# Thirteen small weight loads behind the normalised rows in the queue, their compositions later on ScalarE and TensorE

### What is the reference?

```python
xn = _layernorm(x, axis=-1)
x = x + _L0_gnn_ref(xn, edge_attr_3, <thirteen 64x64 weights>, edge_index) + _L0_mix_ref(xn[None], ...)[0]
x = x + _L0_ffn_ref(_layernorm(x, axis=-1)[None], ...)[0]

# in _L0_gnn_ref, s0, s1 = the rows of xn at src; r = edge_vector / its length; sh1 = SQ3 * r
s0, s1 = _lin(x0[src], x1[src], ls0, ls1)
h0, h1 = _lin(*_fctp(s0, s1, sh1, t1_00, t1_11, t1_01, t1_10), lh0, lh1)
act = softmax(concat([leaky_relu(h0) @ lsc * INV_MUL, 0], axis=-1))
agg = segment_sum(act * concat(_fctp(h0, h1, sh1, t2_00, t2_11, t2_01, t2_10)), dst)
# in _L0_mix_ref, for each head: kv = k^T v / N, k and v the heads of xn normalised, out = q kv
```

### Which lines change?

The thirteen loads of the small weights are issued after the five writes of the normalised rows instead of before them. On TensorE the first two transposes of these weights stand behind the tables of the destinations instead of ahead of them. On ScalarE the copies between the compositions stand behind the squares of the second block, the deviation of the second block and the squares of the third stand between the third and the fourth copy, and the last copy comes ahead of the third deviation.

```diff
--- before.py
+++ after.py
@@ -467,8 +467,6 @@
                 sp.dma_start(raw[64:full, :], rows[64:full]).then_inc(raw_loaded, 16)
                 sp.dma_start(raw[full:G, 0:LAST * c], dram[full * w:full * w + LAST * c].rearrange("(p e) -> p e", p=1)) \
                     .then_inc(raw_loaded, 16)
-            for k, w in enumerate(names):
-                sp.dma_start(wsm[:, k, :], t["L0_gnn_" + w]).then_inc(w_loaded, 16)
 
             def write_xn(j0, j1):
                 sp.dma_start(xn_rows[0:112, j0:j1, :], xn_sb[0:112, j0:j1, :]).then_inc(xn_written, 16)
@@ -479,6 +477,8 @@
                 else:
                     sp.wait_ge(xn_ready, b - ACT_NB + 1)
                 write_xn(b * JB, (b + 1) * JB)
+            for k, w in enumerate(names):
+                sp.dma_start(wsm[:, k, :], t["L0_gnn_" + w]).then_inc(w_loaded, 16)
             with nc.allow_non_contiguous_dma(reason="256 elements"):
                 for col, w in ((kw_col, "kln_weight"), (kb_col, "kln_bias")):
                     sp.dma_start(col[:, :], t["L0_mix_" + w].rearrange("h a c -> (h a c)").rearrange("(c p) -> p c", p=128)) \
@@ -727,15 +727,15 @@
             tables((ps2[:, 1, 512:1024], attr_cols, 3, 0), (ps3[:, 0, :], attr_cols, 3, 1), (ps3[:, 1, :], attr_cols, 3, 2))
             pe.wait_ge(edge_rows_ready, 1)
             tables((ps2[:, 1, 0:512], src_f[:, :], 1, 0))
+            pe.wait_ge(edge_rows_ready, 2)
+            tables((ps2[:, 0, 0:512], dst_f[:, :], 1, 0), (ps2[:, 0, 512:1024], loc_f[:, :], 1, 0))
+            pe.transpose(ps1[0:1, 1, 0:G], dlow[:, 0:1], ident[0:G, 0:G])
+            pe.transpose(ps1[0:1, 1, 128:128 + G], dspread[:, 0:1], ident[0:G, 0:G]).then_inc(spread_col, 1)
             pe.wait_ge(w_loaded, 16 * len(names))
             pe.wait_ge(consts_ready, 10)
             pw = ps1[:, 0, :]
             pe.transpose(pw[0:M, 0:M], W["lin_src_w1"], ident[0:M, 0:M])
             pe.transpose(pw[0:M, M:128], W["lin_src_w0"], ident[0:M, 0:M]).then_inc(w_mm, 1)
-            pe.wait_ge(edge_rows_ready, 2)
-            tables((ps2[:, 0, 0:512], dst_f[:, :], 1, 0), (ps2[:, 0, 512:1024], loc_f[:, :], 1, 0))
-            pe.transpose(ps1[0:1, 1, 0:G], dlow[:, 0:1], ident[0:G, 0:G])
-            pe.transpose(ps1[0:1, 1, 128:128 + G], dspread[:, 0:1], ident[0:G, 0:G]).then_inc(spread_col, 1)
             pe.wait_ge(w_copied, 1)
             for k, (a, b) in enumerate((("tp1_w11", "tp1_w00"), ("tp1_w10", "tp1_w01"))):
                 o = 128 + 128 * k
@@ -1171,23 +1171,25 @@
                 act.activation(agg[:, k, :], zero[:, 0:1].to_broadcast([128, NW]), ACT.Copy).then_inc(agg_zeroed, 1)
 
             squares(0)
-            pw = ps1[:, 0, :]
-            act.wait_ge(w_mm, 1)
-            act.activation(lin_t[:, :], pw[0:M, 0:128], ACT.Copy).then_inc(w_copied, 1)
             act.wait_ge(edge_len_steps, 1)
             act.activation(edge_len[:, 1, :], edge_len[:, 0, :], ACT.Sqrt).then_inc(edge_len_steps, 1)
             take_cols(edge_dst[:, :], ps2[:, 0, 0:512], 5)
             take_cols(edge_loc[:, :], ps2[:, 0, 512:1024], 6)
+            deviation(0)
+            squares(1)
+            pw = ps1[:, 0, :]
+            act.wait_ge(w_mm, 1)
+            act.activation(lin_t[:, :], pw[0:M, 0:128], ACT.Copy).then_inc(w_copied, 1)
             act.wait_ge(w_mm, 2)
             act.activation(tp_t[:, :, :].rearrange("p a b -> p (a b)"), pw[0:M, 128:384], ACT.Copy,
                            scale=c_tp * c_lin * c_lin).then_inc(w_copied, 1)
-            deviation(0)
-            squares(1)
             act.wait_ge(w_mm, 3)
             act.activation(w_f[:, M:128], pw[:, 0:M], ACT.Copy)
             act.activation(ba_t[:, :], pw[0:M, 128:256], ACT.Copy)
             act.activation(d_t[:, 0:M], pw[0:M, 256:320], ACT.Copy)
             act.activation(c_t[:, M:128], pw[0:M, 320:384], ACT.Copy).then_inc(w_copied, 1)
+            deviation(1)
+            squares(2)
             act.wait_ge(w_mm, 4)
             act.activation(w_f[:, 0:M], pw[:, 0:M], ACT.Copy, scale=c_tp)
             act.activation(w_q[:, :], pw[:, M:128], ACT.Copy, scale=c_tp * SQ3)
@@ -1197,9 +1199,7 @@
 
             act.activation(w_sc[0:M, 0, 0:M], wsm[:, len(names) - 1, :], ACT.Copy, scale=c_lin)
             act.activation(w_sc[M:128, 1, 0:M], wsm[:, len(names) - 1, :], ACT.Copy, scale=c_lin).then_inc(w_copied, 1)
-            deviation(1)
             act.wait_ge(w_mm, 5)
-            squares(2)
             act.activation(w_up[:, :], ps1[:, 0, 256:384], ACT.Copy).then_inc(w_copied, 1)
             deviation(2)
             squares(3)
```

### What does the profiler show before the change?

The page is one execution under the profiler, slowest core; times in us unless marked ns, Lnnn a source line. Parts: engine busy times, 40 slices in busy tenths (PEclk is TensorE's granted clock), DMA queues, the critical chain, the costliest instruction groups (busy, mean ns, idle before and its releaser), DMA issues.

```text
span 1109.8 us, 25884 instructions
## 1 busy us (share of the span) xinstructions
PE 1043.8 (94%) x8051; PEld 994.4 (90%) x8052; DVE 763.5 (69%) x1950; ACT 634.4 (57%) x1995; POOL 648.5 (58%) x730
## 2 busy tenths in 40 slices
PE   1669999999999999999999989999999999999996
PEld 1559999999999999999999977999999999999995
DVE  7989999999999999999996777333333333333331
ACT  4367556555555555555555767656555566555561
POOL 6776777777777777777751315344444444444442
PEclk9998999999999999999999998999999999999998
DMA  9333333333333333333330344872222222222221
GB/s 248 107 95 91 110 109 109 105 112 108 111 112 109 113 110 108 112 113 105 105 87 2 112 137 195 281 232 43 33 34 37 38 37 34 34 37 38 38 33 19
DMA packets 46215, 105.17 MB, mean 95 GB/s; under 512 B 13585, under 2 KB 24386, under 8 KB 43985
## 3 DMA queue, kind: packets, MB, share of 16 engines
q0 software_dynamic: 30720, 69.24, 25.7%
q1 hardware_dynamic: 15428, 35.09, 9.9%
q10 hardware_dynamic: 26, 0.33, 0.1%
HBM read 87.68 MB, written 16.94 MB: 94 GB/s over the span
## 4 chain that ended last, share of the span: by engine, by line
PE 42%; DVE 16%; issue 13%; POOL 11%; ACT 9%; DMA 4%; DVEq 3%; POOLq 0%; SPq 0%; ACTq 0%
PE ps L1061 18%; PE ps L1075 17%; POOL xg L593 11%; ACT e L1243 6%; DMA xg<-xn_rows,idx_st 4%; DVEq L1698 3%; DVE prod L1586 2%; DVE agg L1705 2%; DVE neg_top L1605 2%; PE ps L935 1%; ACT agg L1171 1%; PE ps L1045 1%; DVE hot L1613 1%; PE ps L931 1%; DVE xg L1594 1%
## 5 line engine op out<-in xcount | busy, mean ns | idle before, releaser
L593 POOL DMA_INDIRECT xg<-xn_rows,idx_st x416 | 412.1, 991 | 134.0 <-issue 123.4
L881 PE MATMUL ps<-sel,xg 128*128 128x120 f32 x2496 | 300.0, 277 | 0.5 <-DVE sel L1687 0.3
L881 PEld LDWEIGHTS ps<-sel,xg 128*128 128x128 f32 x2496 | 287.9, 192 | 6.5 <-DVE sel L1687 5.9
L1432 ACT ACTIVATE ht_sb<-ps,b_cur 128x128 f32<-128x128 f32 x448 | 128.1, 369 | 170.2 <-PE ps L1061 170.2
L1243 ACT ACTIVATE e<-ps,neg_top 128x65 f32<-128x65 f32 x416 | 125.4, 317 | 156.6 <-DVE neg_top L1605 156.5
L1061 PEld LDWEIGHTS ps<-xst,w_st 128*128 128x128 f32 x1792 | 209.5, 192 | 4.5 <-issue 1.7
L1061 PE MATMUL ps<-xst,w_st 128*128 128x128 f32 x1792 | 209.9, 276 | 1.1 <-ACT ht_sb L1432 1.1
L695 POOL DMA_INDIRECT out<-y_sb,put_st x56 | 108.9, 1945 | 161.8 <-DVE y_sb L2049 148.5
L1075 PE MATMUL ps<-w_sb,ht_sb 128*128 x880 | 198.9, 379 | 0.0
L1075 PEld LDWEIGHTS ps<-w_sb,ht_sb 128*128 128x128 f32 x880 | 163.6, 191 | 19.9
L2046 DVE TENSOR_TENSOR y_sb<-ps,b_bc 128x256 f32<-128x256 f32 x55 | 23.4, 425 | 177.0 <-PE ps L1075 173.8
(11 more groups left out here) (310 smaller groups left out, 1396.8 us busy)
## 6 DMA issues: line engine op xcount, KB each, us to landing
w_sb<-in_L_ffn_W SPq DMA_DIRECT2D x16, 1024.0 KB, 6.9
xg<-xn_rows,idx_st POOLq DMA_INDIRECT x416, 2.8
x_sb<-in_x SPq DMA_DIRECT2D x5, 560.0 KB
xn_rows<-xn_sb SPq DMA_DIRECT2D x5, 560.0 KB
xn_t<-xn_rows SPq DMA_DIRECT2D x25, 112.0 KB
expert_in_rows<-xf_sb SPq DMA_DIRECT2D x12, 224.0 KB
out<-x_sb SPq DMA_DIRECT2D x12, 224.0 KB
b_bc<-in_L_ffn_b SPq DMA_DIRECT2D x1, 1024.0 KB, 4.9
```

What stands on the lines that cost most here:

```text
L593: pool.indirect_dma_start(xg[:, s, tt, M:M + D], None, xn_dram, bass.IndirectOffsetOnAxis(ap=idx_st[:, s, tt:tt + 1], axis=0)).then_inc(ma ...
L881: mm = pe.matmul(ps3[:, s, col:col + n], xg[:, r, tt, lhs0:lhs0 + 128], sel[:, s, lo:lo + n], start=(tt == 0), stop=(tt == TG - 1))
L1432: ins = act.activation(ht_sb[:, o % 2, c, :], h_of(c), ACT.Gelu, bias=b1_cur[:, o % 2, c:c + 1])
```

### What were the times without the change?

| | before |
|---|---|
| median of three runs | 1112.12 us (1111.82 to 1112.92) |
| the profiled execution's time | 1111.5 us |
| its span in the trace | 1109.8 us |
| TensorE matmul busy | 1043.8 us (94%) |
| VectorE busy | 763.5 us (69%) |
| GpSimd busy | 648.5 us (58%) |
| ScalarE busy | 634.4 us (57%) |
| chain that ended last, shares of the span | PE 42%, DVE 16%, issue 13%, POOL 11%, ACT 9%, DMA 4% |

### What did the forecast say?

VectorE was taken to hold the opening and GpSimd the loop after it; weights 5 us later, about 3 us regained and a VectorE wait of 0 to 0.5 us summed to +0.2 us: 1112.3 us, range 1110.5 to 1114.3 us.

### Faster or slower?

Run time stayed within half a per cent, up by 0.45%.

| | before | after |
|---|---|---|
| median | 1112.12 us | 1117.4 us |
| ratio to before | | 1.0045, 95% interval 1.0034 to 1.0055 |
| the profiled execution's span | 1109.8 us | 1114.9 us |
| first head products on TensorE | 44.06 us | 49.88 us |
| first products of the edge loop | 64.29 us | 68.44 us |

The change made the kernel slower by 0.45%, 5.3 us in the medians.

The account below looks back on a forecast made before the run.

Parts of the forecast that it names:

- VectorE's work holds the opening with hardly a gap: Opening: VectorE's work follows on itself with hardly a gap from 23.8 us to the edge loop's first products at 64.4 us.
- The end moves with the moment at which GpSimd goes on after the full ring: Edge loop: GpSimd waits 4.86 us for a ring buffer, then gathers almost without a wait from 94.74 to 575 us.
- The writes of the normalised rows land sooner without the loads ahead of them: Sync queue: 208 KB fewer ahead of the writes; the first gather can start up to 3 us earlier, without reaching the end.
- The weights are there at about 35 us, after thirteen issues in 7.6 us and a landing of 3.1 us: Sync queue: issues begin at 24.2 us, end near 32 us; compositions then begin 5 us later than 30.76 us.
- About 3 us come back because ScalarE's copies no longer stand among other work: Compositions: copies no longer among edge roots and squares, about 3 us back; head products at about 46 instead of 44.06 us.
- VectorE waits 0 to 0.5 us for hx: Opening: head products end near 50 us, VectorE wants hx's first part at 49.41 us, the second 0.7 us later.
- The way to slower: Weights' landing again 9.3 us: compositions end near 51 us, VectorE waits some 4.5 us, about 1116.6 us; slower given 0.13.

### Why was the prediction wrong?

The main cause: the thirteen small weights, which TensorE used from 25.07 us on before, were there only at 40.07 us. The head products stand behind all composition steps in TensorE's list, so they began at 49.88 us instead of 44.06 us. VectorE, which holds the opening, waited 4.34 us for the two parts of hx that these products release, and the opening grew by 4.15 us. With the weights still at 39.58 us, but the last two composition steps moved behind head products, the kernel took 1111.53 us, 0.9997 of before; with the loads alone put back in front it took 1112.24 us, 0.9997 of before. Together the two show it. The prediction had this mechanism; the term that failed is the time to issue the loads, 13.91 us where it had 7.6 us.

- *VectorE's work holds the opening with hardly a gap.* Right in the main: its busy time there is 55.10 us before and 55.16 us after. But in the kernel before the chain of waits also goes over TensorE's head products for 5.49 us (56.89 to 62.38 us), and VectorE waited 0.52 and 0.35 us for them there.
- *The end moves with the moment at which GpSimd goes on after the full ring.* Right. That moment moved by 4.01 us and the median by 5.3 us, with an interval of the ratio of 0.34 to 0.55%, that is 3.8 to 6.1 us.
- *The writes of the normalised rows land sooner without the loads ahead of them.* Wrong, and it did no harm. The last packet of the sync queue's five writes ended at 33.40 us, where it was at 32.04 us before, and the first gather started at 34.02 us instead of 32.67 us. (Executions differ here: with the loads put back in front the last packet ended at 33.80 us.) In the kernel before, the last packet of the loads had ended at 21.66 us, ahead of the issue of the last write at 23.8 us. What that write shared the DMA engines with was ScalarE's write of the last 13 partitions, issued at 24.08 us. The lines are those of its queue in the 12 us from 24 us on, before and after, in packets, MB and share of the 16 engines' time: the same packets took more of it.

```profile
q10 hardware_dynamic: 26, 0.33, 13.7%
```

```profile
q10 hardware_dynamic: 26, 0.33, 23.0%
```

- *The weights are there at about 35 us, after thirteen issues in 7.6 us and a landing of 3.1 us.* This is the step that failed. The landing was even shorter (2.04 us for the last load). The issuing took 13.91 us, from 24.68 to 38.59 us: 1.76 us for the first, 4.40 us for the second, 1.27 us for the third, 0.60 us each for the others. So the weights came at 40.07 us and not at 35 us. The 7.6 us, from 9.99 us to 17.62 us, were also those of twelve loads; all thirteen took 8.14 us in the kernel before, from the first row of its sync queue's loads on:

```profile
9.48 1.11 SPq L471 DMA_DIRECT2D wsm<-in_L_gnn_lin_src_w  x2
```

The hold was to be seen before the change: the two small DMAs that stood in the same place behind the writes took 1.55 and 3.51 us to issue in the kernel before, where the timeline of the sync queue has them so:

```profile
24.27 1.55 SPq L484 DMA_DIRECT2D kw_col<-in_L_mix_kln_weight  x1
...
25.86 3.51 SPq L484 DMA_DIRECT2D kb_col<-in_L_mix_kln_bias  x1
```

The same two took 0.59 and 0.47 us in the changed kernel, where they stand behind the loads. The estimate took the cost of an issue from the place that the loads left and not from the place to which they went. With ScalarE's write of the last 13 partitions cut into five DMAs the second issue took 1.81 us, the weights came at 37.06 us and the kernel took 1114.08 us; so a part of the hold is that write, and the rest is open. The Trainium skill's page "DMA: Bandwidth & Descriptors", section "Issuing engines are not separate DMA queues", says that the time to initiate a DMA is usually small relative to the DMA itself. This trace does not agree for such small loads: the last one took 0.60 us to issue, of 2.04 us from issue to landing, and the thirteen issues took 13.91 us in all.
- *About 3 us come back because ScalarE's copies no longer stand among other work.* Right in size, and about half of it for another reason. From ScalarE's first copy to the first head products it was 13.30 us before (30.76 to 44.06) and 9.35 us after (40.53 to 49.88), 3.95 us less. But the last composition on TensorE, the row below of before and then of after, ended at 42.05 and at 49.79 us, so the compositions themselves took 2.03 us less (11.29 and 9.26 us). The other 1.92 us were there because TensorE, done with the compositions before, had waited 1.71 us for VectorE to fill hx. That this made up for a saving that was smaller than forecast is luck.

```profile
41.42 0.63 PE L758 MATMUL ps<-w_v,rep 64*128 64x64 f32 x2
```

```profile
49.16 0.63 PE L758 MATMUL ps<-w_v,rep 64*128 64x64 f32 x2
```

- *VectorE waits 0 to 0.5 us for hx.* The sum was right in its form and had the wrong arrival in it. It had the head products at 46 us. Where they began at 46.65 us, with the loads put back in front, the refills of the second block did not wait and the time was 1112.24 us, the same as before. At 46.87 us, with the loads late and ScalarE's write cut into five, they waited 0.88 and 0.69 us, and at 49.88 us, in the changed kernel, 3.65 and 0.69 us.
- *The way to slower* that was named, weights that need 9.3 us to land, ended at 4.5 us of waiting and 1116.6 us. That is close to what happened (4.34 us and 1117.4 us), but by luck: the weights were late by the hold of the issuing queue and not by the landing. The landing was doubted, and the issuing was not.

### What carries over to other kernels?

A DMA's cost in a queue is read at the place to which it is to move: look at how long the DMAs that are issued there now take to issue, not only how soon they land. Before a load is moved back, list what stands behind its first use in the list of the engine that uses it; here that was the work which freed the bottleneck's buffers. If a late input is wanted all the same, let the work that does not need it go ahead in that engine's list: with two steps of the compositions moved behind head products, weights that came 14.5 us late cost nothing that could be measured.

### What was not expected of the hardware?

Taking thirteen loads out of the queue ahead of the writes did not bring the writes to an end sooner; cutting a small write beside them did. ScalarE's 325 KB of the last 13 partitions go out as 13 packets of 25,600 bytes, which took 2.02 us each on average before and 3.39 us after. In the experiment that sent them as five DMAs, they were 65 packets of 5,120 bytes of 0.37 us each. The last packet of the sync queue's writes then ended at 29.67 us instead of 33.40 us (32.04 to 33.80 us in the five traces with one DMA), and the first gather started at 31.60 us instead of 34.02 us. Whether the smaller packets or the larger number of DMAs did it, no run parts. The Trainium skill's page "DMA: Bandwidth & Descriptors", section "Queues, rings and completion order", says that a DMA engine takes turns between the queues and changes over only when a whole packet is done. The numbers fit that; the turns themselves are in no row. The 13 large packets took 2.02 and 2.66 us on average in the two traces with the loads ahead of the writes, and 3.13 to 3.39 us in the three with the loads behind them; why, no run here shows.
